# The shared expert's stage taken into the gather step of the second routing

## What was changed

The stage shared_stage is gone. Its body is now a class, SharedBeside, whose parts are called from the second step of route1 (the first routing, route0, is called without it). The same products, activations and additions are made, in the same order for each engine, with these differences:

- hp lies in the four tp buffers and yp in the two lp buffers of the routing, which are no longer used in that step; lp is declared a full bank wide for it.
- SyncE issues the weights and the loads of chunks 0 to 2 first in the step; the stores and loads of the loop (sync_rest) stand between the loads of CB and the wait for idx.
- TensorE starts with ups(0) after the last small matmul of the selection (L1109).
- VectorE adds the bias of chunk 0 ahead of its wait for CB. Addition k, with the bias of the next chunk ahead of it where k is even, stands behind the read of gather n = 4k + 3.
- The two steps of the old stage, with their barriers, are gone; the routing stage has 15 semaphores more.

```diff
+    def sync_rest(self, sp):
+        NG, NB = self.NG, self.NB
+        for i in range(NG):
+            sp.wait_ge(self.s_y, 2 * i + 2)
+            for p in self.EDGE:
+                sp.dma_start(self.tiles(self.h_out, i)[p], self.ht[i % NB][p]).then_inc(self.s_out[i % NB], 16)
+            if i >= 1 and i - 1 + NB < NG:
+                sp.wait_ge(self.s_out[(i - 1) % NB], 32 * ((i - 1) // NB + 1))
+                self.load(sp, i - 1 + NB)
+        for i in range(NB):
+            sp.wait_ge(self.s_out[i], 32 * ((NG - 1 - i) // NB + 1))
...
+        def downs(k):
+            pe.wait_ge(self.s_a, (k + 1) * FC)
+            if k >= 2:
+                pe.wait_ge(self.s_y, k - 1)
...
+    def biased(self, dve, i):
+        if i == 0:
+            dve.wait_ge(self.s_w, 64)
+        dve.wait_ge(self.s_in[i % self.NB], 32 * (i // self.NB + 1))
+        t = self.ht[i % self.NB]
+        self.nc.vector.tensor_tensor(t[:], t[:], self.bd[:, None, :].to_broadcast([HT, CT, D]), ALU.add).then_inc(self.s_b, 1)
+
+    def added(self, dve, k):
+        i = k // 2
+        if k % 2 == 0:
+            if i + 1 < self.NG:
+                self.biased(dve, i + 1)
+            dve.wait_ge(self.s_b, i + 1)
+        dve.wait_ge(self.s_dn, k + 1)
+        t = self.ht[i % self.NB][:, 4 * (k % 2):4 * (k % 2) + 4, :]
+        self.nc.vector.tensor_tensor(t, t, self.yp[k % 2], ALU.add).then_inc(self.s_y, 1)
...
-        lp = [st.ps(f"lp{i}", [HT, CT, E]) for i in range(2)]
+        lw = [st.ps(f"lp{i}", [HT, 512]) for i in range(2)]
+        lp = [t[:, 0:CT * E].rearrange("p (k e) -> p k e", e=E) for t in lw]
...
+                if beside:
+                    beside.biased(dve, 0)
                 dve.wait_ge(s_cb, 32)
...
                     V.tensor_scalar(wnd[n % NW][:], wnd[n % NW][:], slot[:, g:g + 1], None, ALU.is_le, ALU.add, accum_out=place[:, e, g:g + 1]).then_inc(s_hit, 1)
+                    if beside and n % 4 == 3:
+                        beside.added(dve, n // 4)
...
                 nc.tensor.matmul(cp[:, 0:1], before[:], take[:], start=True, stop=True).then_inc(s_cp, 1)
+                if beside:
+                    beside.tensor(pe)
...
+                if beside:
+                    beside.sync_first(sp)
                 sp.wait_ge(s_cum, 1)
...
+                if beside:
+                    beside.sync_rest(sp)
                 sp.wait_ge(s_idx, 1)
```

More of the change, by code:

```diff
@@ L901, in route_stage @@
+def route_stage(nc, c, name, E, cap, xnT, Wr, br, xp, idx_out, cum, ends, beside=None):
     C = 128 // E
@@ L934, in route_stage @@
         idx = st.sb("idx", [HT, E, G], U32)
-        lp = [st.ps(f"lp{i}", [HT, CT, E]) for i in range(2)]
+        lw = [st.ps(f"lp{i}", [HT, 512]) for i in range(2)]
+        lp = [t[:, 0:CT * E].rearrange("p (k e) -> p k e", e=E) for t in lw]
         tp = [st.ps(f"tp{i}", [128, 4, 128]) for i in range(4)]
         cp = st.ps("cp", [128, 4])
+        if beside:
+            beside.allocate(st, [t[:].rearrange("p a t -> p (a t)")[:, 0:4 * HT] for t in tp], [t[:].rearrange("p (a d) -> p a d", a=4) for t in lw])
         s_xt = [st.sem(f"chunk_loaded{q}") for q in range(NB)]
@@ L1006, in _ @@
                     for k in range(CT):
-                        ins = nc.tensor.matmul(lp[q % 2][:, k, :], xt[q % NB][:, k * HT:(k + 1) * HT], wr[:], start=True, stop=True)
+                        ins = nc.tensor.matmul(lp[q % 2][:, k], xt[q % NB][:, k * HT:(k + 1) * HT], wr[:], start=True, stop=True)
                     ins.then_inc(s_lp, 1)
@@ L1028, in _ @@
                     dve.wait_ge(s_lp, q + 1)
-                    V.tensor_tensor(L[:, i0:i0 + CT, :, cc], lp[q % 2][:], bias[:, None, :].to_broadcast([HT, CT, E]), ALU.add).then_inc(s_l, 1)
+                    V.tensor_tensor(L[:, i0:i0 + CT, :, cc], lp[q % 2], bias[:, None, :].to_broadcast([HT, CT, E]), ALU.add).then_inc(s_l, 1)
                 dve.wait_ge(s_l, NQ)
@@ L1109, in _ @@
                 nc.tensor.matmul(cp[:, 0:1], before[:], take[:], start=True, stop=True).then_inc(s_cp, 1)
+                if beside:
+                    beside.tensor(pe)
+            if beside:
+                @block.scalar
+                def _(act):
+                    beside.scalar(act)
             @block.sync
             def _(sp):
+                if beside:
+                    beside.sync_first(sp)
                 sp.wait_ge(s_cum, 1)
@@ L1292, in _ @@
                     downs(n)
[L1295 to L1400, removed]
@@ L4192, in build_audio_tower @@
         cum1, ends1 = scratch("cum1", E * NT, HT), scratch("ends1", E * NT)
-        route_stage(nc, c, "route1", E, cap, xnT, a["L1_ffn_gate_w"], None, xp, idx, cum1, ends1)
-        shared_stage(nc, c, xnT, *g("sw1", "sb1", "sw2", "sb2"), hA, hB)
+        route_stage(nc, c, "route1", E, cap, xnT, a["L1_ffn_gate_w"], None, xp, idx, cum1, ends1,
+                    SharedBeside(nc, xnT, *g("sw1", "sb1", "sw2", "sb2"), hA, hB))
         experts_stage(nc, c, "experts1", E, cap, a["L1_ffn_w1"].shape[2], 1, ACT.Gelu_apprx_tanh, xp, idx,
```

73 lines of the change are left out of this document (72 added, 1 removed).

## The program it belongs to

```python
logits = jnp.einsum('gsd,de->gse', xg, gate_w)
probs = jax.nn.softmax(logits, axis=-1)
flat_probs = probs.transpose(2, 0, 1).reshape(En, T)
scores, tok_idx = jax.lax.top_k(flat_probs, cap)      # cap = 15744 / 16 = 984
toks = xf[tok_idx]
h = jax.nn.gelu(jnp.einsum('ecd,edh->ech', toks, w1) + b1[:, None, :])
y = (jnp.einsum('ech,ehd->ecd', h, w2) + b2[:, None, :]) * scores[..., None]
routed = jnp.zeros_like(xf).at[tok_idx.reshape(-1)].add(y.reshape(-1, Dn))
shared = jax.nn.gelu(xf @ sw1 + sb1) @ sw2 + sb2      # 128 -> 512 -> 128
out = (routed + shared).reshape(Bn, Sn, Dn)
```

## Baseline

| | us |
|---|---|
| median of 3 runs | 16662.29 |
| the profiled execution | 16674.8 |
| its span | 16673.1 |
| second step of route1, first count to the issue of the store of idx | 4140.9 to 4521.6 |
| gathers of route1, first to last issued | 4282.9 to 4517.1 |
| shared stage, first DMA to the first DMA of experts1 | 4526.1 to 4772.1 |

### Its profile

How to read it: one execution, slowest core, us unless ns; L and a number is a source line. 1 busy time by engine, 2 the same in 40 slices (tenths; PEclk the granted TensorE clock), 3 DMA queues, 4 the chain that set the end, 5 groups by cost and what they waited for, 6 DMA issues and landing times. The chain is left out here.

```text
span 16673.1 us, 559454 instructions
## 1 busy us (share of the span) xinstructions
PE 12656.6 (76%) x241671; PEld 9915.3 (59%) x241671; DVE 9813.7 (59%) x25450; ACT 6770.6 (41%) x17683; POOL 2666.9 (16%) x1779
## 2 busy tenths in 40 slices
PE   5605687886186499898988978988888885867887
PEld 4503475665154377777777757766666674745554
DVE  5461247776411566666666657777777755437885
ACT  3100125663021366666666653333333331336652
POOL 0018500000447011111111111111111100000001
PEclk9555558886586699999999988888888896968986
DMA  0412321003133211111111112222222244158873
GB/s 22 115 23 45 77 53 38 21 22 84 38 74 50 83 27 26 27 27 26 27 26 26 27 36 52 51 54 52 55 52 52 53 118 133 38 159 253 251 189 75
DMA packets 1829101, 1109.32 MB, mean 67 GB/s; under 512 B 1097198, under 2 KB 1751441, under 8 KB 1808657
## 3 DMA queue, kind: packets, MB, share of 16 engines
q1 hardware_dynamic: 1599239, 1015.52, 24.4%
q0 software_dynamic: 227328, 57.19, 2.4%
HBM read 585.55 MB, written 484.53 MB: 64 GB/s over the span
## 5 line engine op out<-in xcount | busy, mean ns | idle before, releaser
L2939 PE MATMUL recur_acc<-recur_R,recur_E 128*32 128x128 f32 x49152 | 1574.0, 280 | 46.9 <-POOL recur_R L2859 27.8
L2939 PEld LDWEIGHTS recur_acc<-recur_R,recur_E 128*32 128x32 f32 x49152 | 1352.4, 112 | 111.8 <-issue 65.6
L2475 ACT ACTIVATE delta_B1l<-delta_pS 64x256 f32<-64x256 f32 x1968 | 743.5, 378 | 709.2 <-PE delta_pS L2375 684.1
L2475 ACT ACTIVATE delta_B0l<-delta_pS 64x256 f32<-64x256 f32 x1968 | 743.4, 378 | 622.3 <-PE delta_pS L2375 601.5
L3000 DVE TENSOR_TENSOR recur_pr<-recur_K,recur_e 124x64 f32<-124x64 f32 (+31 forms) x1024 | 751.2, 734 | 217.6 <-ACT recur_e L2881 172.0
L2510 POOL TENSOR_TENSOR delta_QK<-delta_QK,delta_mx 128x512 f32<-128x512 f32 x369 | 379.7, 1043 | 3043.2 <-DVE delta_mx L2563 3043.2
L2948 PE MATMUL recur_acc<-recur_U,recur_W 8*32 8x64 f32 (+1 forms) x32768 | 785.0, 244 | 101.1 <-ACT recur_W L2868 95.4
L2948 PEld LDWEIGHTS recur_acc<-recur_U,recur_W 8*32 8x32 f32 (+1 forms) x32768 | 596.8, 123 | 350.5 <-ACT recur_W L2868 346.1
L2868 ACT ACTIVATE recur_W<-recur_wT 8x128 f32<-8x128 f32 (+15 forms) x1024 | 278.1, 272 | 1293.9 <-PE recur_wT L2921 1277.3
L2881 ACT ACTIVATE recur_e<-recur_H,recur_mx 124x64 f32<-124x64 f32 x1008 | 350.6, 348 | 1053.2 <-DVE recur_mx L3027 1052.9
L3026 DVE SCALAR_TENSOR_TENSOR recur_H<-recur_acc,recur_rm,recur_H 124x64 f32<-124x64 f32 (+1 forms) x1536 | 436.2, 284 | 545.9 <-PE recur_acc L2948 505.5
(11 more groups left out here) (629 smaller groups left out, 33983.9 us busy)
## 6 DMA issues: line engine op xcount, KB each, us to landing
scr<-rel_BD SPq DMA_DIRECT2D x128, 1288.0 KB
rel_sc<-scr SPq DMA_DIRECT2D x128, 861.0 KB
xnT<-ln_xT SPq DMA_DIRECT2D x64, 492.0 KB, 3.0
kr<-delta_QK SPq DMA_DIRECT2D x492, 64.0 KB, 2.3
ur<-delta_Uf SPq DMA_DIRECT2D x492, 64.0 KB, 2.2
zz<-delta_Z SPq DMA_DIRECT2D x492, 64.0 KB, 2.2
recur_K<-kr SPq DMA_DIRECT2D x64, 448.0 KB
recur_H<-zz SPq DMA_DIRECT2D x64, 448.0 KB
```

Of the source, the lines that this page charges most:

```text
L2475: ins = nc.scalar.activation(new[h, :, 0, :], pS[k][HALF[1 - x], 0:4, :], ACT.Copy)
L2939: nc.tensor.matmul(acc[a][32 * q:32 * q + 32, 0:2 * FD].rearrange("p (w d) -> p w d", w=2), E[a][:, EQ * q + 32 * j:EQ * q + 32 * j + 32], ...
```

## A guess before measuring

Bound: the barrier-ended chain of gathers, then the shared stage with its addition-to-load loop. Removing 250.4 us of old stage, less what comes back, gains 227.3 us: 16662.3 - 227.3 = 16435.0 us, range 16414 to 16472.

## Measured

New time over old: 0.9883, so faster.

| | before | after |
|---|---|---|
| median, us | 16666.65 (4 runs, 16660.84 to 16676.90) | 16466.04 (4 runs, 16449.81 to 16472.16) |
| profiled execution | 16674.8 | 16469.8 |
| first gather to the first DMA of experts1 | 489.1 | 280.9 |

The ratio is 0.9883, 95% interval 0.9871 to 0.9894: 200.6 us less. Forecast were 227.3 us less, time 16435 in a range of 16414 to 16472. The measured time lies in that range, and 6 us above 16460, the end of the forecast's own, narrower range. On a second chip the same two kernels gave 16636.69 and 16420.90 us, ratio 0.9871 (0.9855 to 0.9888).

The account below looks back on a forecast made before the run.

Parts of the forecast that it names:

- first gather to addition 3: Start of the gather loop: addition 3 paced by gather 15, at 4330.0, with the table's predicted 47.1 us.
- 13 turns: Additions 3 to 29 beside the gathers: 14.25 us plus 0.82 us for gather traffic, say 15.1 us each.
- additions 29 to 31: End of the shared expert's loop, where no load is needed: 10.29 us, as before.
- last stores' landing: On SyncE, idx waits behind the landing of the last stores: between 0 and 4.2 us, half taken, 2.1 us.
- border of the step: From the issue of idx's store to the next stage's first DMA: 4.47 us.
- rival 3: TensorE's clock falls in the loop; at 0.72 the turn is 18.9 us, gain 174, time 16488; chance 0.13.
- The 15 semaphores "at nothing": At the routing stage's border: 15 added semaphores were costed at nothing.
- The cover of the first loads: At the step's start, 13 DMAs issued ahead on SyncE would be free; without that cover they would cost 10.75 us.
- rival 1: Gathers are the bound in the loop: turns fall to 13.66 us, gain 242.6, time 16420; chance 0.14.
- Rival 4: SyncE's loads and the gathers hold each other up: slower than before, 16720 us with turns of 37 us; chance 0.02.
- rival 5: No overlap: additions come through only once the gathers are over, time as before, 16650 to 16665; chance 0.02.
- rival 2: GpSimd is blocked under VectorE's bias additions: 16 x 1.23 = 19.7 us on the gathers, time 16439; chance 0.06.

Follow-up runs that it names:

- fills: Changed kernel with the second routing's 128 gathers each replaced by two GpSimd fills of SBUF: mean turn 14.12 us; 16404.01 us, on a fixed token list.
- loadfirst: Changed kernel with SyncE issuing the loads of chunk i + 2 ahead of the stores of chunk i: median 16398.73 us, mean turn 13.75 us.
- the three profiles: The changed kernel profiled three times without an edit: mean turns 16.36, 15.86 and 16.83 us.
- ahead4: Changed kernel with four buffers of xT and ht instead of three: median 16399.07 us, mean turn 13.85 us.
- best: Changed kernel with four xT and ht buffers, 16 window buffers in the second routing and additions placed earlier in VectorE's list: median 16392.73 us, ratio to before 0.9858.
- lateadd: Changed kernel with all 32 additions behind the 128th read in VectorE's list: 16614.82 us, 460.5 us from first gather to experts1.
- second profile: The changed kernel run again without an edit: mean turn 15.86 us, 274.0 us from first gather to experts1.
- twoinput: Changed kernel with eight further two-input VectorE additions while GpSimd issues gathers 0 to 7: 299.6 us from first gather to experts1.
- four profiles of this loop: Three profiles of the unedited changed kernel and one with eight further VectorE additions: mean turns 16.36, 15.86, 16.83 and 17.02 us.

## Afterwards

### Why the prediction was right, and where its terms were off

The direction, the range and the mechanism held, the size less so: the time is above the forecast's own range (16426 to 16460), and lies in the stated one by the part that was added for the clock. The loop "addition, load, ups, downs, addition" was named as the bound, and it is. Against the profiled execution, counted from the first gather, the sum said 261.9 us to experts1 and it is 280.9:

| term | predicted | measured | off by |
|---|---|---|---|
| first gather to addition 3 | 47.1 | 48.1 | +1.0 |
| 13 turns | 15.1 each, 196.3 | 16.36 each, 212.7 | +16.4 |
| additions 29 to 31 | 10.3 | 10.29 | 0 |
| addition 31 to the end of the last stores' issue | 1.58 | 1.58 | 0 |
| last stores' landing | 2.1 | 2.90 | +0.8 |
| border of the step | 4.47 | 5.32 | +0.85 |

**The mis-sized term** is the turn. "If it delays the 5.15 us of transfer in proportion, a turn gets 0.82 us longer": the traffic of the gathers costs 1.5 to 1.9 us a turn in waits, about twice that. That it is the traffic, and that the stores ahead of the load are a large part of the burst, was shown (fills, loadfirst). The packets in the traces say where the proportion fell short. From the end of the load's issue to the ups the gathers' packets take 0.8 to 0.95 us of all 16 engines' time (means of the three profiles): over the stretch it was applied to, the share was right. But they take 1.15 to 1.3 us counted from the odd addition on, as the stores stand ahead of the load, and the same 28158 packets of SyncE's queue take longer beside them. DMA queues (packets, MB, share of 16 engines) from addition 3 to addition 29, before and then changed:

```profile
q1 hardware_dynamic: 28158, 19.65, 43.5%
```
```profile
q1 hardware_dynamic: 28158, 19.65, 40.1%
q0 software_dynamic: 10282, 6.74, 17.1%
```

43.5% of 185.30 us are 80.6 us of the engines' time, 40.1% of 212.68 are 85.3: 0.36 us more a turn (0.3 to 0.45 in the three profiles). With the 1.15 to 1.3 us that is 1.5 to 1.7 us of the 1.5 to 1.9. This sum is read from the traces, and no run varied its parts one by one.

**The clock (rival 3)** was priced as a fall for good, to 0.72, with a chance of 0.13. What came was a piece of it: two to six slow spells in 13 turns, behind waits of 2 us and more, 1.8 to 8.6 us in all. I had said that the turn has an idle 1.5 us and left it there; the mean wait was 1.9 to 2.4 us, and the slow spells stand behind the longer ones.

**Other terms.** The 15 semaphores "at nothing" cost 0.85 us at each of the two borders of the routing stage: 5.32 against 4.47 us at the second, and 5.31 us between the end of the last issue of the gates' stores (4144.14) and the next step's first DMA (4149.45) at the first. In the kernel before, the first border took 4.52 us to VectorE's first operation (4136.20 to 4140.72), in the changed one 5.36 (4144.14 to 4149.50). Three semaphores more, for the fourth buffer, make the second border 5.49 us in ahead4 and 5.47 in best, so the count is the cause: some 0.06 us each. The comparison of two borders with different counts had misled me; the shared stage's 4.50 us also held the landing of its last stores. The cover of the first loads held: the first ups come at 4264.2, with no wait for them. TensorE stood 37.7 us before addition 0, the clock came back some 6 us later, and addition 3 came 1.0 us late. The gathers alone (rival 1) are what binds once the load is out of the way, at 13.75 to 13.85 us a turn. Rival 4 and 5 did not come; lateadd shows what rival 5 would have been.

**The rule of the Trainium skill** (rival 2) holds in one direction, and was harmless here. In the changed kernel one gather of 128 took 2.19 us: it began at 4332.86, while the bias addition of 4332.57 to 4333.79 ran. The others had begun before the bias addition did, or GpSimd stood for buffers then. So the price I gave to it, 16 x 1.23 us, was too high by the measure of "who starts first", and L1092 in the earlier trace rows started behind its gather, so that row could not speak on the case at all. In all profiles, a gather that begins under such an addition ends 1.27 to 1.30 us after the addition does, as long as 0.2 us or more of the addition is left: 1.59 us for one that came near its end (second profile), 2.46 us for one that came at its start (ahead4).
The Trainium skill (SBUF — State Buffer, on the two separate sides of SBUF) says that whichever of the two operations starts first has the shared ports for the whole instruction. For a gather that starts second the traces agree, as just said. For an addition that starts second they do not. One such pair (timeline, changed kernel):

```profile
4352.44 1.41 POOL L1269 DMA_INDIRECT route_wnd<-cum,route_row  x1 [0.31 <-DVE route_wnd L1220]
4352.45 1.25 DVE L1003 TENSOR_TENSOR route_sh_ht<-route_sh_ht,route_sh_bd 123x1024 f32<-123x1024 f32 x1 [0.28 <-DMA route_sh_ht<-hA]
```

The addition began 0.01 us behind the gather and ended before it, in 1.25 us beside the 1.22 us without a gather; no addition that began under a gather took more than 1.26 us in any of these profiles.

The medians give 200.6 us, and the step 208.3 us in the two profiled executions; the difference lies in stages with the same code and within their drift.

### What to carry to other kernels

When a stage is moved beside another, its loops go along: look for the loop that bounds it (here an addition that releases a buffer, whose load is then waited for), and take the transfer out of it first, by one more buffer or by issuing the load ahead of the stores. Price added traffic over the whole way from the release of a buffer to the landing of its load, with the stores that stand ahead, and not over the load alone. And in an in-order queue the place of an instruction can be worth the whole gain: behind the reads instead of between them, the additions leave 29 of over 200 us.

### What was not expected of the hardware

- A gather that GpSimd issues while VectorE adds two SBUF tiles ends 1.27 to 1.30 us after the addition, and takes up to 2.46 us instead of 1.41 (2.17 to 2.22 us three times in a row in twoinput). VectorE is not slowed, and an addition that begins under a running gather is not held either (1.22 to 1.26 us).
- The gathers take 15.5% of the DMA engines' time (4290 to 4560), and a load of 492 KB beside them, behind 492 KB of stores, makes TensorE wait 1.5 to 1.9 us longer a turn. Issued ahead of the stores it makes it wait in two turns of 13, for at most 0.95 us.
- TensorE's clock fell around all nine waits of 2.98 us or more in four profiles of this loop, around 7 of 19 of 1.99 to 2.96 us and around none shorter, and stayed at 1.00 when two products (1.88 us together) were put into the wait.
- 15 semaphores more for SyncE to clear cost 0.85 us at a step's border, and three more on top 0.15 to 0.2 us.
